# Layer norms moved into the attention loop, first loads split over two queues, and buffer waits moved to first use, in a two-layer gated cross-attention and expert kernel

### What does this kernel compute?

```python
def cross_attention_1(X1, X2, QW, Qb, KW, Kb, VW, Vb):     # (8, 256, 512): attends over the 512 columns
    q = jnp.einsum('ndl,ed->nle', X1, QW) + Qb
    k = jnp.einsum('ndl,ed->nle', X2, KW) + Kb
    v = jnp.einsum('ndl,ed->nle', X2, VW) + Vb
    attn = jax.nn.softmax(jnp.einsum('nqd,nkd->nqk', q, k), axis=-1)
    return jnp.swapaxes(jnp.einsum('nqk,nkd->nqd', attn, v), -1, -2)

x = x + jnp.tanh(g_xattn[0]) * cross_attention_1(_layernorm(x), ctx_2048, ...)
x = x + jnp.tanh(g_ffn[0])   * _mixture_32(_layernorm(x), ...)
x = x + jnp.tanh(g_xattn[1]) * masked_cross_attention_2(_layernorm(x), ctx_2048, mask)
x = x + jnp.tanh(g_ffn[1])   * _mixture_8(_layernorm(x), ...)
```

### What does the change do?

Five edits. Before the attention loop VectorE normalises batches 0 and 1 only; in iteration i it normalises batch i+2, after the softmax of batch i+1, and the last iteration is split off. The loads of the first context, of the attention biases and of the gains are issued from ScalarE's queue. A square root of a constant on ScalarE stands ahead of the first one that is needed. The first batch projects keys before queries, and the wait for the norms stands at the first query projection. At mixture two TensorE waits for the banks after two tiles, and VectorE for the `Y` buffers ahead of the first output.

```diff
--- before.py
+++ after.py
@@ -310,10 +310,7 @@
             for q, (lo, hi) in enumerate(PARTS):
                 sp.dma_start(X[:, lo:hi, :], x_v[:, lo:hi, :]).then_inc(x_in[q], 16)
                 if q == 0:
-                    sp.dma_start(gain_in[:], gains.to_broadcast([P, 4])).then_inc(w_in, 16)
                     sp.dma_start(W[:], w_qkv).then_inc(w_in, 16)
-                    sp.dma_start(WB[:], b_qkv).then_inc(w_in, 16)
-                    sp.dma_start(C, context(0)).then_inc(ctx_in, 16)
             sp.dma_start(gate0_sb[:], gate0).then_inc(routing_in, 16)
             sp.dma_start(gate1_sb[:], gate1).then_inc(routing_in, 16)
             sp.wait_ge(const_ok, 4)
@@ -581,16 +578,20 @@
                 act.activation(rstd[k][:, lo:hi, :], mv[k][:, lo:hi, 1:2], ACT.Sqrt,
                                bias=eps_t[:, 0:1]).then_inc(std_ok[k], 1)
 
+            act.dma_start(C, ctx[bass.ds(0, 1), :, :].rearrange("a (j p) l -> p (a j) l", p=P)).then_inc(ctx_in, 16)
+            act.dma_start(WB[:], b_qkv).then_inc(w_in, 16)
+            act.dma_start(gain_in[:], gains.to_broadcast([P, 4])).then_inc(w_in, 16)
             act.wait_ge(const_ok, 2)
+            act.activation(negmax4[:, 0:1], eps_t[:], ACT.Sqrt)
             roots(0, *PARTS[0], PARTS[0][1])
             act.wait_ge(w_in, 48)
             act.activation(gain[:], gain_in[:], ACT.Tanh).then_inc(gain_ok, 1)
             act.wait_ge(gain_ok, 1)
             act.activation(vbg[:], WB[:, 2, :], ACT.Copy, scale=gain[:, 0:1]).then_inc(vbias_ok, 1)
 
-            def project(n):
-                for j in range(4):
-                    act.wait_ge(qk_mm, at(n, 4, j + 1))
+            def project(n, order=range(4)):
+                for k, j in enumerate(order):
+                    act.wait_ge(qk_mm, at(n, 4, k + 1))
                     dst, b = (qT, 0) if j < 2 else (kT, 1)
                     act.activation(dst[:, j % 2, :], bank[j][:], ACT.Identity,
                                    bias=WB[:, b, j % 2:j % 2 + 1]).then_inc(act_attn1, 1)
@@ -607,7 +608,7 @@
                     act.activation(attn[:, j, :], bank[4 + j][:], ACT.Exp, bias=negmax[:, j:j + 1],
                                    accum_out=sumexp[:, j:j + 1]).then_inc(act_attn1, 1)
 
-            project(0)
+            project(0, (2, 3, 0, 1))
             roots(0, PARTS[0][1], T, T)
             values(0)
             exps(0)
@@ -780,9 +781,10 @@
             def project(n, parts=range(4)):
 
                 pe.wait_ge(ctx_in, at(n, 16, 16))
-                pe.wait_ge(xl_ready, at(n, 2, 2))
                 for j in parts:
                     w, e = j // 2, j % 2
+                    if j == 0:
+                        pe.wait_ge(xl_ready, at(n, 2, 2))
                     for d in range(TB):
                         rhs = XL[:, bass.ds(n * TB + d, 1), :] if w == 0 else C[:, d, :]
                         mm = pe.matmul(bank[j][:], W[:, w, d, e * P:(e + 1) * P], rhs,
@@ -980,7 +982,7 @@
                     mm = pe.transpose(bank[2][0:size, k * P:(k + 1) * P], hm[:, k * size:(k + 1) * size], ident[:])
                 mm.then_inc(M["ht_mm"], 1)
 
-            def experts(M, m, wu, wd, width, size, gmax):
+            def experts(M, m, wu, wd, width, size, gmax, banks_free=None):
                 pe.sem_inc(M["up_mm"], 1)
                 pe.sem_inc(M["down_mm"], 1)
                 quads = quads_of(pe, m, gmax)
@@ -1019,6 +1021,8 @@
                 tr(1, 16)
                 hidden_transposes(M, 1, size)
                 up(1, e[1])
+                if banks_free:
+                    banks_free()
                 for b in range(2, 4):
                     tile(b, b, 16, e)
                 with pe.Fori(1, quads) as i:
@@ -1125,8 +1129,7 @@
             shared_down(2)
             shared_down(3)
             pe.wait_ge(table_ok[1], 1)
-            pe.wait_ge(MS["scaled"], T)
-            experts(M1, 1, w1_sb, w2_sb, F1, P, G1)
+            experts(M1, 1, w1_sb, w2_sb, F1, P, G1, lambda: pe.wait_ge(MS["scaled"], T))
 
 
         @block.vector
@@ -1154,6 +1157,10 @@
                 dve.tensor_scalar(dst, X[:, bass.ds(t, 1), :], mv[k][:, bass.ds(t, 1), 0:1], rstd[k][:, bass.ds(t, 1), 0:1],
                                   ALU.subtract, ALU.mult).then_inc(done, 1)
 
+
+            def norm0(n):
+                for j in range(TB):
+                    norm(0, XL[:, bass.ds(n * TB + j, 1), :], n * TB + j, xl_ready)
 
             for n, parts in ((1, range(1)), (2, range(1, len(PARTS)))):
                 lo, hi = PARTS[parts[0]][0], PARTS[parts[-1]][1]
@@ -1164,8 +1171,7 @@
                 moments(0, lo, hi)
                 inverse(0, lo, hi, n)
                 dve.wait_ge(mv_ok[0], hi)
-                for t in range(lo, hi):
-                    norm(0, XL[:, t:t + 1, :], t, xl_ready)
+                norm0(n - 1)
 
             def softmax(n):
                 def scale(j):
@@ -1203,12 +1209,19 @@
                 tile_stats(k, n * TB + d)
 
             softmax(0)
-            with dve.Fori(0, NB - 1) as i:
+
+            def next_batch(i, ahead):
                 attn_out(i)
                 outputs(i)
                 softmax(i + 1)
+                if ahead:
+                    norm0(i + 2)
                 for d in range(TB):
                     row_stats(1, i, d, dve_attn1, at(i, 6, 6 + 5 + d))
+
+            with dve.Fori(0, NB - 2) as i:
+                next_batch(i, True)
+            next_batch(NB - 2, False)
             attn_out(NB - 1)
 
 
@@ -1402,7 +1415,7 @@
                 dve.tensor_copy(hT[0:size, 0:2, :],
                                 bank[2][0:size, 0:2 * P].rearrange("p (k q) -> p k q", k=2)).then_inc(M["ht_ready"], 1)
 
-            def experts(M, m, gmax, size, middle, weighted, n_e, needs_expert):
+            def experts(M, m, gmax, size, middle, weighted, n_e, needs_expert, outputs_gone=()):
                 quads = quads_of(dve, m, gmax)
                 gath, scat = gathered(M), scattered(M)
 
@@ -1430,6 +1443,9 @@
                         weights((b + 1) % 4, e[b + 1], ahead)
                     hidden_out(M, g + 1, size)
                     if not first:
+                        if free is None:
+                            for s in outputs_gone:
+                                dve.wait_ge(s, 16 * T // 2)
                         y(g - 1, (b - 1) % 4, e[b - 1], free)
 
                 def entering(g):
@@ -1582,9 +1598,7 @@
 
             dve.wait_ge(biases_in, 32)
             dve.wait_ge(lists_ok, 2)
-            for b in range(2):
-                dve.wait_ge(out_stored[b], 16 * T // 2)
-            experts(M1, 1, G1, P, middle1, weighted1, E1, True)
+            experts(M1, 1, G1, P, middle1, weighted1, E1, True, out_stored)
 
 
 # ---- launch: one core; numpy only lays the arrays out ----
```

### Where does the old version spend its time?

The page is one execution under the profiler, slowest core; times in us unless marked ns, Lnnn a source line. Parts: engine busy times, 40 slices in busy tenths (PEclk is TensorE's granted clock), DMA queues, the critical chain, the costliest instruction groups (busy, mean ns, idle before and its releaser), DMA issues.

```text
span 1201.5 us, 16100 instructions
## 1 busy us (share of the span) xinstructions
PE 1059.5 (88%) x3776; PEld 594.4 (49%) x3777; DVE 534.7 (45%) x1351; ACT 291.3 (24%) x638; POOL 383.0 (32%) x305
## 2 busy tenths in 40 slices
PE   6799999873187999999999999949989998989995
PEld 3355555431043555555555555536633444656663
DVE  5733444589962333333333333357751230344443
ACT  3122332132042222222222222224433211222221
POOL 2600000030001455555555555400060114355563
PEclk9799999996555999999999999979999999999998
DMA  9011000040001777788787777662232123477663
GB/s 287 6 52 52 35 35 35 18 158 1 9 0 40 169 178 182 189 188 212 166 208 183 189 165 190 142 238 105 88 115 96 38 105 137 90 165 159 133 142 54
DMA packets 60986, 142.74 MB, mean 119 GB/s; under 512 B 14871, under 2 KB 14999, under 8 KB 60448
## 3 DMA queue, kind: packets, MB, share of 16 engines
q0 software_dynamic: 25984, 51.56, 23.3%
q1 hardware_dynamic: 34976, 90.88, 22.0%
HBM read 105.63 MB, written 47.51 MB: 127 GB/s over the span
## 4 chain that ended last, share of the span: by engine, by line
PE 77%; DVE 12%; DMA 5%; issue 3%; ACT 2%; DVEq 1%; SPq 0%; POOLq 0%; POOL 0%; ACTq 0%
PE bank L1003 21%; PE bank L974 15%; PE bank L823 5%; PE bank L851 5%; PE bank L1106 5%; PE bank L1096 5%; PE bank L807 4%; PE bank L788 4%; PE bank L956 3%; PE bank L1067 2%; PE bank L1049 2%; PE bank L796 2%; PE bank L980 2%; DVE XL L1154 2%; DMA X<-x 1%
## 5 line engine op out<-in xcount | busy, mean ns | idle before, releaser
L1003 PE MATMUL bank<-wbuf,XE 128*128 x640 | 222.1, 491 | 1.2 <-ACT XE L679 1.0
L974 PE MATMUL bank<-wbuf,hT 96*128 x320 | 150.7, 593 | 0.7 <-issue 0.7
L1003 PEld LDWEIGHTS bank<-wbuf,XE 128*128 128x128 f32 x640 | 116.4, 192 | 66.3 <-issue 3.6
L1402 DVE COPY hT<-bank 96x256 f32<-96x256 f32 (+1 forms) x116 | 48.9, 422 | 122.8 <-PE bank L980 122.8
L701 ACT ACTIVATE sg<-bank 128x192 f32<-128x192 f32 x80 | 26.4, 330 | 306.6 <-PE bank L1003 306.6
L1457 DVE TENSOR_TENSOR hm<-bank,sg 128x192 f32<-128x192 f32 x80 | 28.7, 358 | 151.2 <-ACT sg L701 151.2
L515 POOL DMA_INDIRECT x_d<-Y,si x40 | 63.5, 1588 | 95.8 <-DVE Y L1460 52.4
L515 POOL DMA_INDIRECT x_d<-XL,si x40 | 63.5, 1587 | 78.0 <-DMA x_d<-Y,si 29.1
L679 ACT ACTIVATE XE<-bank 128x512 f32<-128x512 f32 x116 | 68.7, 592 | 23.5 <-PE bank L851 15.1
L974 PEld LDWEIGHTS bank<-wbuf,hT 96*128 96x128 f32 x320 | 54.5, 190 | 39.7 <-issue 39.4
L1003 PE MATMUL bank<-cbuf,XE 128*128 x288 | 70.7, 390 | 2.4 <-ACT XE L679 2.4
(11 more groups left out here) (234 smaller groups left out, 1565.2 us busy)
## 6 DMA issues: line engine op xcount, KB each, us to landing
wbuf<-w_up SPq DMA_DIRECT2D x32, 768.0 KB, 4.5
wbuf<-w_down SPq DMA_DIRECT2D x32, 384.0 KB, 5.5
cbuf<-w SPq DMA_DIRECT2D x16, 512.0 KB, 5.1
qkv<-ctx SPq DMA_DIRECT2D x8, 512.0 KB, 3.5
x_d<-X SPq DMA_DIRECT2D x8, 512.0 KB, 2.8
rows_d<-XL SPq DMA_DIRECT2D x4, 1024.0 KB, 6.0
cbuf<-ctx_t SPq DMA_DIRECT2D x8, 512.0 KB, 4.3
cbuf<-ctx SPq DMA_DIRECT2D x8, 512.0 KB, 3.4
```

What stands on the lines that cost most here:

```text
L974: mm = pe.matmul(bank[3 + b][:], hT[0:size, k, :], wd(k), start=(k == 0), stop=(k == 1))
L1003: mm = pe.matmul(bank[1][:, 0:width], XE[:, c, :], place(wu, e, c), start=(c == 0), stop=(c == KC - 1))
```

### How long did it take before?

| | |
|---|---|
| median of 3 runs | 1205.31 us (1204.23 to 1208.42) |
| profiled execution | 1203.17 us, span 1201.5 us |
| mean granted clock of TensorE | 0.936 of full |
| TensorE busy with matmuls | 1059.5 us (88%) |
| VectorE busy | 534.7 us (45%) |
| ScalarE busy | 291.3 us (24%) |
| GpSimd busy | 383.0 us (32%) |
| up-projection matmuls of mixture two (L1003, bank<-cbuf,XE) | 288, 70.7 us busy |

### What was expected?

It took TensorE to set the pace in the attention loop; −13 − 1 + 23 + 12 − 3 = +18 us gave 1223 us, range 1208 to 1233, slower at 0.89.

### What happened to the run time?

The kernel now needs 1.2% more time.

The changed kernel took 1220.32 us (median of 4 runs, 1215.77 to 1226.25), the kernel before 1204.95 us beside it: 1.012 times as long, 95% interval 1.0098 to 1.0141. The profiled execution took 1221.09 us, its span is 1219.4 us, the mean granted clock 0.932.

The account below looks back on a forecast made before the run.

Parts of the forecast that it names:

- The stop: In the attention loop, TensorE waits about 3.8 us for the norms behind the softmax in six batches: +23 us.
- The clock: In the attention loop, TensorE's clock falls after each stop, 2 us on each: +12 us.
- The sign in the profile before: Ahead of mixture two, after 3.01 us of idle, eight matmuls took 3.78 us instead of 1.96.
- the case that the clock does not fall: In the attention loop, the stops come without a fall of the clock: the time would be 1211 us.
- The early start: Before the first softmax, two norms instead of fourteen: −13.2 us; loads on the second queue and keys first: about −1.
- The microsecond put on the loads and the order of the projections: At the start, loads on the second queue and keys first start TensorE earlier: about −1 us, an estimate.
- the later wait: At mixture two, the wait moves behind the first two tiles; idle and slow matmuls shrink: −3 us.

### Why was the prediction right?

It foretold 1223 us (1208 to 1233), slower; measured were 1220.32 us.

**The main cause: the norms stand behind a softmax that ends after TensorE wants them.** In iteration i VectorE normalises batch i+2 after the softmax of batch i+1, and TensorE's next step after the scores of batch i+1 is the query projection of batch i+2. The softmax trails the scores: maximum, exponential, reciprocal and scale of the last block all come after them. TensorE stood 3.32 us in each of six batches, 19.9 us. With the two norms one place earlier, in VectorE's idle time ahead of the softmax, the kernel took 1190.17 us: 1.4% less than the kernel before, where the changed kernel took 1.2% more, some 30 us between the two. So neither moving the norms into the loop nor the work of it costs anything; the place does.

**The stop was foretold as 3.8 us, and was 3.32.** The prediction took the norms at 0.5 to 1.08 us each. In the long row of norms of the kernel before they took 15.15/14 = 1.08 us on average, while GpSimd was adding the value bias to the tiles already done; in the loop two take 1.00 us (91.44 to 92.44), since GpSimd begins only at 92.24, when the first is done and the second nearly so. The Trainium skill ("SBUF — State Buffer", in "Who interferes with whom") says that VectorE and GpSimd share a pair of ports under an exclusive lock. The two times point the same way, 1.08 us a norm beside GpSimd and 0.50 without it; that the ports are the reason, no run here shows.

**The clock was foretold to cost 12 us, and cost 12.7.** The sign in the profile before was one stop of 3.01 us ahead of mixture two, after which, with 1.00 us more of idle time in between, eight matmul instructions took 3.78 us instead of 1.96. From this the prediction put 2 us on each stop. The six projections after the stops took 43.56 us instead of 30.90, 2.1 us each; that one earlier stop gave the price so closely is in part luck, since the single stops cost from 1.7 to 3.2 us. In the second of these six projections the granted clock was 0.95, 0.50, 0.50, 0.50, 0.84 and 1.00 in successive microseconds (1.00 is 2.4 GHz, 0.50 is 1.2 GHz). That the idle time is what does it, a kernel with matmuls in the stops shows: with three unread matmuls in each stop the granted clock was 1.00 all through all six query projections, they took 3.70 us where 5.39 had been measured, and the time was 1210.52 us, with 1206.87 for the kernel before beside it. The prediction had given 1211, with 1205 before, for the case that the clock does not fall. The Trainium skill ("TensorE: Matmul & The Clock Gate", in "HAM oscillation — how this bites in real kernels") describes the same pattern, a wait in every turn of a loop after which each turn starts at the lower clock. Here each of the six stops was followed by the lower clock (0.50), but in three of them it came only after the projection had begun.

**The early start, by fewer norms ahead of the loop and by earlier loads, was foretold as 13.2 + 1 us, and was 13.9.** The V product of the first batch began at 39.60 us instead of 53.48. Of this 13.2 us are the norms: from the start of the query projection to the V product it took 39.60 − 30.99 = 8.61 us, where the kernel before took 21.82 and its steady batch 8.62. The projection itself began only 0.67 us earlier (30.99 instead of 31.66): TensorE's first matmul, at 10.40 instead of 10.55 us, waited now for the gains, which came last on ScalarE's queue. The microsecond put on the loads and the order of the projections is not shown: the three other kernels with the same loads began that projection at 30.36, 31.64 and 31.77 us.

**At mixture two the later wait was foretold to win 3 us, and won 2.0.** TensorE went on to the first transposes without its stop of 3.01 us and stood 2.25 us ahead of the up-projection instead; its first down-projection was 4.3 us closer to the end of the shared expert, and 2.3 us of that went again before the end. Where they went was not looked into. The size is loose: from the end of the shared expert to the end of the span it took 184.0 us before and 182.0 in the changed kernel, but 178.9 to 182.7 in the three other kernels with the same edit. With the norms put back ahead of the loop, the other four edits together took 0.27% off, about 3 us.

The terms as measured are 19.9 + 12.7 − 13.9 − 2.0 = 16.7 us, the medians differ by 15.4 and the two spans by 17.9. The 1.2 us that the spans have more lie between: from the last V product of the first attention to the end of the shared expert it took 787.0 us instead of 785.8, and why was not looked into.

### What carries over to other kernels?

When work is moved into a pipelined loop, ask of its new place what the engine has to finish ahead of it, and when the consumer wants it: here the consumer wanted the norms at the end of the scores, the place behind the softmax gave them 3.3 us later, and a place with 3.4 us to spare stood one step earlier. On TensorE count a stop that comes back in every batch at more than its length: here 3.3 us of idle time cost 5.4 us on average. Not every stop does: the one of 2.25 us at mixture two left the granted clock at 1.00.

### What had not been expected of the hardware

The clock did not always fall in the stop itself. After the second of the six stops the first microsecond of the projection still ran at 0.95, and the half clock came after it, with TensorE busy; after the third and fourth it also came only then. After the first stop it was at half at once, and that projection took 8.34 us instead of 7.11 (columns: stretch, its length, busy time of PE, PEld, DVE, ACT and POOL, granted clock, DMA share, GB/s):

```profile
57.00:60.20 3.20, 0.00 (x0) 0.00 (x0) 2.88 (x8) 0.78 (x2) 0.27 (x1) 0.87 0.00 0
60.30:61.30 1.00, 1.00 (x2) 0.48 (x3) 1.00 (x2) 0.00 (x0) 1.00 (x2) 0.50 0.00 0
...
65.30:66.30 1.00, 1.00 (x2) 0.34 (x1) 0.00 (x0) 0.00 (x0) 0.00 (x0) 0.55 0.00 0
66.30:67.30 1.00, 1.00 (x4) 0.51 (x3) 0.00 (x0) 0.36 (x1) 0.00 (x0) 1.00 0.00 0
```

After the sixth stop it was at half at once too, but only for 3 us instead of 5, and that projection took 6.88 us. So stops of one length, 3.32 us each, cost between 1.7 and 3.2 us of slow matmuls; what decides between them, no run here shows.
